# Attention pass of a four-layer graph network: edge weights as columns, segment maxima by scans, head node rescaled

**Trace summary.** How to read it: one execution, slowest core, us unless ns; L and a number is a source line. 1 busy time by engine, 2 the same in 40 slices (tenths; PEclk the granted TensorE clock), 3 DMA queues, 4 the chain that set the end, 5 groups by cost and what they waited for, 6 DMA issues and landing times.

```text
span 9096.3 us, 189355 instructions
## 1 busy us (share of the span) xinstructions
PE 6186.6 (68%) x19234; PEld 4186.8 (46%) x19235; DVE 6214.0 (68%) x24157; ACT 2722.3 (30%) x8287; POOL 6094.0 (67%) x6313
## 2 busy tenths in 40 slices
PE   4777777777555555556266676666567777777776
PEld 2444444446444444445134343334355555555554
DVE  6555555556666666666766666666878888888888
ACT  0000000002222222223333333333235555555554
POOL 5777777772777777775377777777336666666664
PEclk6555555555555555556555555565555555555555
DMA  4334334342333333331111111111021111111111
GB/s 100 94 95 96 95 95 96 94 95 55 81 81 81 82 81 81 81 82 44 37 40 40 40 40 40 40 40 40 9 71 34 34 34 34 34 34 34 34 34 44
DMA packets 905205, 544.18 MB, mean 60 GB/s; under 512 B 746217, under 2 KB 804331, under 8 KB 905036
## 3 DMA queue, kind: packets, MB, share of 16 engines
q0 software_dynamic: 200896, 311.00, 15.7%
q10 hardware_dynamic: 519168, 191.00, 8.0%
q1 hardware_dynamic: 185100, 41.79, 2.3%
HBM read 436.31 MB, written 106.87 MB: 60 GB/s over the span
## 4 chain that ended last, share of the span: by engine, by line
POOL 47%; issue 24%; DVE 12%; PE 8%; DVEq 6%; DMA 1%; POOLq 1%; ACT 0%; ACTq 0%; SPq 0%
POOL gathered_rows L447 47%; PE PS L587 2%; DVE new_max L1102 2%; PE PS L581 2%; DVEq L943 2%; DVE old_max L1096 2%; DVEq L1075 1%; DVE work L1075 1%; DVE work L1107 1%; DVE R L1119 1%; DVE tile_max L1089 1%; PE PS L513 1%; DVEq L939 1%; DVEq L1096 1%; DVEq L1119 1%
## 5 line engine op out<-in xcount | busy, mean ns | idle before, releaser
L447 POOL DMA_INDIRECT gathered_rows<-table,staged_index x6252 | 5988.4, 958 | 2746.7 <-issue 1857.1
L565 PE MATMUL PS<-work 128*128 128x96 f32 (+1 forms) x6656 | 2514.5, 518 | 1547.4 <-ACT work L709 812.0
L565 PEld LDWEIGHTS PS<-work 128*128 128x128 f32 x6656 | 1617.1, 302 | 2444.5 <-DVE work L976 1278.9
L985 DVE TENSOR_TENSOR R<-R,PS 128x96 f32 (+1 forms) x4992 | 1431.9, 287 | 885.6 <-PE PS L565 773.8
L565 PE MATMUL PS<-gathered_rows,work 128*128 x3328 | 937.7, 435 | 501.1 <-ACTq L675 298.5
L565 PEld LDWEIGHTS PS<-gathered_rows,work 128*128 128x128 f32 x3328 | 766.5, 315 | 1019.9 <-issue 1016.5
L955 DVE TENSOR_SCALAR work<-iota,dst_in_block 128x128 f32<-128x128 f32 x3328 | 1013.6, 305 | 316.2 <-issue 295.4
L587 PE MATMUL PS<-gathered_rows,work 128*128 x3328 | 1068.6, 423 | 191.9 <-issue 166.5
L587 PEld LDWEIGHTS PS<-gathered_rows,work 128*128 128x128 f32 x3328 | 855.7, 317 | 463.9 <-issue 453.7
L709 ACT ACTIVATE work<-work 128x96 f32<-128x96 f32 x1664 | 470.3, 283 | 1507.5 <-DVE work L970 1421.8
L970 DVE TENSOR_TENSOR work<-gathered_rows,R 128x96 f32<-128x96 f32 x1664 | 433.0, 260 | 669.3 <-ACTq L675 656.5
(11 more groups left out here) (157 smaller groups left out, 5072.7 us busy)
## 6 DMA issues: line engine op xcount, KB each, us to landing
gathered_rows<-table,staged_index POOLq DMA_INDIRECT x6252, 2.4
edge_products<-R ACTq DMA_DIRECT2D x416, 192.0 KB
R<-edge_products ACTq DMA_DIRECT2D x1664, 48.0 KB
R<-in_eaT ACTq DMA_DIRECT2D x416, 64.0 KB
table<-R SPq DMA_DIRECT2D x21, 672.0 KB, 4.8
staged_index<-src_of_tile SPq DMA_DIRECT2D x784, 4.0 KB
R<-ad_dram SPq DMA_DIRECT2D x1, 6272.0 KB, 19.7
table<-R SPq DMA_DIRECT2D x7, 686.0 KB, 5.9
```

The lines of the kernel that those rows point to most:

```text
L447: pool.indirect_dma_start(ering[L][:, k, 0:W], None, tab[L], bass.IndirectOffsetOnAxis(ap=ib[:, k:k + 1], axis=0)).then_inc(gat[k], 16)
L565: pe.matmul(PS[:, k % 4, 0:W], sel[:, k % 4, :], rhs, start=True, stop=True).then_inc(summed[L], 1)
L985: dve.tensor_tensor(ab, ab, PS[:, k % 4, 0:W], ALU.add).then_inc(added, 1)
```

**Starting point.**

| | before |
|---|---|
| time, median of 3 runs | 9083.72 us |
| time of the profiled execution | 9098.08 us |
| its span | 9096.3 us |
| VectorE busy | 6214.0 us, 68% |
| GpSimd busy | 6094.0 us, 67% |
| TensorE busy | 6186.6 us, 68% |
| ScalarE busy | 2722.3 us, 30% |
| indirect gathers | 6252 of 958 ns, 5988.4 us |
| granted TensorE clock, share of full speed | 0.536 |

**Task.**

```python
h = x @ W
src = concatenate([edge_index[0], loops]); dst = concatenate([edge_index[1], loops])
a_src = h @ att_src;  a_dst = h @ att_dst
e = leaky_relu(a_src[src] + a_dst[dst], 0.2)
m = segment_max(e, dst, N)
e = exp(e - m[dst])
denom = segment_sum(e, dst, N)
alpha = e / (denom[dst] + 1e-16)
out = segment_sum(h[src] * alpha[:, None], dst, N)
return tanh(out + bias)
```

**Modification.** The one-hot matrix is back in the attention pass, and each edge has one weight: a column of 128 numbers scales the gathered rows on ScalarE ahead of the matmul. Sixteen steps form a batch. Per step VectorE makes a turned one-hot matrix in bf16 (with it TensorE brings the destination terms, split in three bf16 parts, to the edges), a one-hot matrix in fp32, and the rescaled addition to the block. Per batch VectorE finds the maxima of the destinations' runs of edges by scans along 16 rows of 128 edges, with TensorE turning small pieces between them, and only the node at a step's head takes a rescale. Ahead of the first pass the kernel builds tables of where runs begin and end and stores them in DRAM. The self-loops, added at the start before, are mixed in at the end by weights of their own. The ring of gathered rows has 64 slots in this pass in place of 32. The diff, cut to its core:

```diff
-SLOTS = (32, 32, 32, 32)
-BEHIND = (1, 1, 1, 4)
+SLOTS = (32, 32, 32, 64)
+COLS = 32
+BEHIND = (1, 1, 1, 12)
+SPAN = 2 * RING
...
+        VECTOR = ("upto", "whole", "break", "start", "run", "kin", "top", "ad", "top_sum", "own_sum", "kin_sum", "logits", "kin_logits",
+                  "shift", "kin_shift", "less", "factor")
+        TURNED = ("as_rows", "last_max", "kin", "top", "rescale")
+        def of_batch(order, name, g, k):
+            return g * (2 * len(order)) + (k // RING * len(order) + order.index(name) + 1)
+        def paced(eng, *stages):
+            top, n = max(s[0] for s in stages), STEPS // SPAN
+            deep = 1 + -(-top // SPAN)
+            def issue(g, first, limit):
+                for lag, fn, every in stages:
+                    c = first - lag
+                    if 0 <= c < limit and c % every == every - 1:
+                        fn(g + c // SPAN, c % SPAN)
+            for i in range(top):
+                issue(0, i, STEPS)
+            with eng.Fori(0, n - deep) as g:
+                for j in range(SPAN):
+                    issue(g, top + j, STEPS)
+            for j in range(deep * SPAN):
+                issue(n - deep, top + j, deep * SPAN)
...
+                    sp.dma_start(wst[:, :], head_dram.broadcast_to([P, SW])).then_inc(s_nbl, 16)
...
+            for c in range(CH):
+                pool.wait_ge(end_mix, (c + 1) * DU)
+                pool.tensor_tensor(H3[:, cut(c), 0:D], H3[:, cut(c), 0:D], bn[:, 2, :].unsqueeze(1).broadcast_to([P, DU, D]), ALU.add)\
+                    .then_inc(end_bias, 1)
...
             def attention_steps():
...
+                def ad_products(g, k):
+                    if k % HALF == 0:
+                        pe.load(slots[0:HALF], block_of_step[:, bass.DynSlice(g * SPAN + k, HALF)])
+                    b = pe.snap(slots[k % HALF], min_val=0, max_val=NB - 1)
+                    o = k % RING * 3
+                    pe.wait_ge(selT_rdy, g * SPAN + (k + 1))
+                    pe.matmul(PS[:, 4 + k // RING, o:o + 3], selT[:, k % 4, :], adS[:, bass.DynSlice(b, 1), :].rearrange("p a f -> p (a f)"),
+                              start=True, stop=True).then_inc(ad_rdy, 1)
...
+                    pe.wait_ge(vec, of_batch(VECTOR, "whole", g, k))
...
+                def carried_column(g, k):
+                    pe.wait_ge(vec, of_batch(VECTOR, "kin", g, k))
+                    pe.matmul(PS[:, 6 + k // RING, P + 32:P + 33], kins, ident[0:1, 0:1], start=True, stop=True).then_inc(turned, 1)
...
                 def sum_tile(g, k):
...
-                pipelined(pe, (10, sum_tile), (3, turn_logits, "pair"), (6, spread_max, "pair"))
+                    pe.wait_ge(sel_rdy, g * SPAN + (3 * STEPS + k + 1))
+                    pe.wait_ge(scaled_rdy, g * SPAN + (k + 1))
+                    pe.matmul(PS[:, k % 4, 0:D + 2], sel[:, k % 4, :], scaled[:, k, :], start=True, stop=True).then_inc(summed[3], 1)
+                paced(pe, (1, ad_products, 1), (30, sum_tile, 1), (1, as_rows, RING), (3, last_row_max, RING), (5, carried_column, RING),
+                      (7, top_columns, RING), (13, spread_rescale, RING))
...
+            act.wait_ge(s_er, 16 * 2 * SCH)
...
+            with nc.allow_non_contiguous_dma(reason="one word per step"):
+                act.dma_start(first_dram[0:SW, :].rearrange("(c p) a -> p c a", p=P), er[:, :, 0:1]).then_inc(s_first, 16)
...
+                act.wait_ge(s_first, 32)
+                act.dma_start(tcol[:, :].bitcast(I32).rearrange("p (c a) -> p c a", a=1), first_dram[1:SW + 1, :].rearrange("(c p) a -> p c a", p=P))\
+                    .then_inc(s_next, 16)
...
+                rows = bounds_dram.rearrange("(c p) e -> p c e", p=P)
+                act.dma_start(rows[:, :, 0:P + 1], starts).then_inc(s_stat, 16)
...
+            act.wait_ge(s_tab, 16 * 3)
...
+            def follow_attention(g, k):
+                if k % GROUP == 0:
+                    tile = act.value_load(t1_of_step[:, bass.DynSlice(g * SPAN + (k + GROUP - 1), 1)], min_val=1, max_val=z.TILES)
+                    act.wait_ge(tiles_in[3], tile)
+                    act.sem_inc(step_ready, GROUP)
+            def slot_rows(regs, k):
+                slot = act.snap(regs[k % HALF], min_val=0, max_val=SLOTS[3] - 1)
+                return ring3[:, bass.DynSlice(slot, 1), :].rearrange("p a f -> p (a f)")
+            def as_column(g, k):
+                if k % HALF == 0:
+                    act.load(sregs[0:HALF], slot64_of_step[:, bass.DynSlice(g * SPAN + k, HALF)])
+                act.copy(asB[:, k // RING, k % RING:k % RING + 1], slot_rows(sregs, k)[:, D + 1:D + 2]).then_inc(as_rdy, 1)
+            def load_dst_rows(step, i):
+                act.dma_start(dstrows[:, i, :, :].rearrange("p k e -> p (k e)"),
+                              dst_dram[bass.DynSlice(step, HALF), :].rearrange("(a k) e -> a (k e)", a=1).broadcast_to([P, HALF * P])).then_inc(dst_in[i], 16)
+            def load_bounds(step, i):
+                act.dma_start(bounds[:, i, :], bounds_dram[bass.DynSlice(step, RING), :]).then_inc(bounds_in[i], 16)
...
+            def next_dst_rows(g, k):
+                if not final(g, k, RING):
+                    act.wait_ge(selT_rdy, g * SPAN + (k + 1))
+                    load_dst_rows(g * SPAN + (k + 1 + HALF), k // HALF % 2)
             def weights(g, k):
...
-            pipelined(act, (0, follow_steps(3)), (0, off_block), (6, rescale), (8, weights, "pair"))
...
+                act.wait_ge(vec, of_batch(VECTOR, "kin_shift", g, k))
+                act.activation(pp[:, k // RING, :], dd, ACT.Exp).then_inc(pp_rdy, 1)
+            def next_bounds(g, k):
+                if not final(g, k, 2 * RING):
+                    load_bounds(g * SPAN + (k + 1 + RING), k // RING)
+            def scale_rows(g, k):
+                if k % HALF == 0:
+                    act.load(sregs[HALF:RING], slot64_of_step[:, bass.DynSlice(g * SPAN + k, HALF)])
+                if k % RING == 0:
+                    act.wait_ge(pp_rdy, g * 2 + (k // RING + 1))
+                act.activation(scaled[:, k, 0:D + 1], slot_rows(sregs[HALF:RING], k)[:, 0:D + 1], ACT.Copy,
+                               scale=pp[:, k // RING, k % RING:k % RING + 1]).then_inc(scaled_rdy, 1)
...
+            paced(act, (0, follow_attention, 1), (0, as_column, 1), (2, next_dst_rows, HALF), (12, weights, RING), (13, next_bounds, RING),
+                  (29, scale_rows, 1))
...
+            for b in range(NB):
+                act.activation(H3[:, b, 0:D], H3[:, b, 0:D], ACT.Copy, scale=ends[:, 1, b:b + 1]).then_inc(end_mix, 1)
...
+            dve.tensor_tensor(starts[:, :, 1:P], er[:, :, 1:P], er[:, :, 0:P - 1], ALU.not_equal)
...
+            dve.wait_ge(s_next, 16)
+            link(dve.tensor_tensor(starts[:, :, P:P + 1], tcol[:, :].bitcast(I32).unsqueeze(2), er[:, :, P - 1:P], ALU.not_equal))
+            link(dve.tensor_scalar(starts, starts, -BIG, None, ALU.mult))
...
+            for c in range(SCH):
+                ins = dve.tensor_tensor_scan(lead[:, c, 1:P], starts[:, c, 1:P], starts[:, c, 1:P], 0.0, ALU.min, ALU.min)
+            link(ins)
+            dve.nop(nofuse=True).then_inc(s_static, 1)
...
             dve.wait_ge(added, add_base)
...
+            dve.memset(carry[:, 1, :], -BIG)
...
+            dve.wait_ge(s_nbl, 16)
+            link(dve.tensor_scalar(wst[:, :], wst[:, :], col[:, 0:1], None, ALU.is_equal))
+            link(dve.memset(A3[:, :, :], 0.0))
+            dve.wait_ge(s_lasts, 16)
+            def turned_one_hot(g, k):
                 if k % HALF == 0:
...
+                    dve.wait_ge(dst_in[k // HALF % 2], g * 32 + (k // RING * 16 + 16))
+                dve.wait_ge(ad_rdy, g * SPAN + (k + 1))
+                dve.tensor_scalar(selT[:, k % 4, :], dstrows[:, k // HALF % 2, k % HALF, :], col[:, 0:1], None, ALU.is_equal).then_inc(selT_rdy, 1)
+            def segment_max(g, k):
+                r = k // RING
+                dve.wait_ge(bounds_in[r], g * 32 + 32)
+                dve.wait_ge(turned, of_batch(TURNED, "as_rows", g, k))
+                dve.tensor_tensor_scan(upto, bounds[:, r, 0:P], PS[0:RING, 6 + r, 0:P], -BIG, ALU.add, ALU.max).then_inc(vec, 1)
+                dve.wait_ge(vec, of_batch(VECTOR, "upto", g, k))
+                dve.tensor_tensor_scan(whole[:, ::-1], bounds[:, r, P:0:-1], upto[:, ::-1], -BIG, ALU.add, ALU.max).then_inc(vec, 1)
+                dve.tensor_tensor(brk, joins[:, r, 0, :], joins[:, r, 1, :], ALU.min).then_inc(vec, 1)
+                dve.tensor_copy(carry[:, r, 0:1], carry[:, 1 - r, RING:RING + 1]).then_inc(vec, 1)
+            def carried_max(g, k):
+                r = k // RING
+                dve.wait_ge(turned, of_batch(TURNED, "last_max", g, k))
+                dve.wait_ge(vec, of_batch(VECTOR, "break", g, k))
+                dve.wait_ge(vec, of_batch(VECTOR, "start", g, k))
```

(127 more changed lines are left out.)

222 lines of the change are left out of this document (99 added, 123 removed).

**Predicted.** The prediction took VectorE to bound the attention pass, with GpSimd's gathers as the floor after the change. It summed 9084 - 295 (pass) + 85 (tables, self-loops) - 20 (broadcast) to about 8855 us, range 8780 to 9000.

**Effect.** Faster: a run takes 3.8% less time than it did.

The changed kernel takes 8746.65 us, the median of three runs (8733.7 to 8746.85), against 9083.72 us before: a ratio of 0.9623, 95% interval 0.9602 to 0.9645, or 337 us less.

The account below looks back on a forecast made before the run.

Parts of the forecast that it names:

- VectorE sets the old pace, and the gathers' pace is the floor, 1959 us: Attention pass before: VectorE takes 1.40 us a step; 1563 gathers at 1.253 us take 1959 us, so at most about 375 gained.
- VectorE would need 1.1 to 1.25 us a step, so the pass would sit partly above the floor, at about 2000 us: Changed attention pass: VectorE's work with register loads takes 1830 to 2080 us, so a pass of about 2000 us was expected.
- The durations that the forecast added: VectorE per step, attention pass: rescaled addition 0.31 us, one-hot 0.31, turned one-hot 0.2 to 0.3, a batch's small instructions 0.25.
- The batch's handoffs might not be covered by the lags: Attention pass: some ten handoffs a batch stall VectorE, 1.5 us a step, ending near 9310 us; slower was given 0.11.
- Register loads: Attention pass, VectorE: included without a size of their own in the 1.1 to 1.25 us a step.
- 32 steps of lag would add a drain of about 40 us after the last gather, on top of the 2000: End of the attention pass: about 40 us of drain makes the pass 2040 us, a gain of about 295.
- 2335 us for the old pass: Attention pass before: 1664 VectorE steps at 1.40 us each take about 2335 us.
- the broadcast of destination terms: Dropped by the change; claimed to give back about 20 us.
- 295 + 20: Forecast savings: about 295 us from the attention pass and about 20 from the dropped broadcast of destination terms.
- The tables ahead of the first pass cost 50 us: Ahead of the first pass: several dependent small transfers, scans and turns cost some 50 us.
- Mixing the self-loops at the end costs 35 us: End of the kernel: 98 scalings on ScalarE cost some 35 us.
- 85 more: Forecast added costs outside the attention pass: tables some 50 us and mixing of self-loops some 35.

**Why the prediction was right on the direction and wrong on the size.**

The main cause: in the attention pass VectorE's own instruction stream, work and register loads together, had held the kernel at 1.404 us a step, and the change shortened that stream enough for the pass to fall to the pace of GpSimd's gathers, one in 1.253 us, 1960 us for 1563 tiles in place of 2318. Leaving out every second gather changed the kernel before by nothing (9083.89 against 9083.88 us) and the changed one by 225 us (to 8521.6 us): the limit moved from VectorE to the gathers. In the kernel before, at full width and at the same granted TensorE clock (0.51), making VectorE's register loads only once brought the step down to 1.252 us and the time to 8830.75 us. With three wide VectorE instructions narrowed as well, the old pass took the same 1959 us between its first and last gather (8702.5 us in all), on its ring of 32 slots and its old lags, though there TensorE's granted clock was higher too (0.63).

Point by point:

- *VectorE sets the old pace, and the gathers' pace is the floor, 1959 us.* Right on both; the gathers took 1959.9 us.
- *VectorE would need 1.1 to 1.25 us a step, so the pass would sit partly above the floor, at about 2000 us.* This step failed: the pass ran at the floor, and with every second gather left out the changed kernel ran at 1.046 us a step, so VectorE needs no more than that. The durations that the forecast added were about right: those of the changed kernel's VectorE rows add up to 943 us in 846 steps, 1.11 us each. But VectorE was busy only 707 us of those 1000, 0.84 us a step, because the recorded durations of neighbouring instructions overlap. In the timeline of the changed kernel (start, duration) an instruction starts before the one ahead of it has ended:

```profile
7029.28 0.27 DVE L1276 TENSOR_SCALAR work<-iota,dst_in_block 128x128 f32<-128x128 f32 x1
7029.47 0.30 DVE L1287 SCALAR_TENSOR_TENSOR R<-R,batch_columns,PS 128x98 f32 x1
7029.70 0.23 DVE L1214 TENSOR_SCALAR work<-R,cols 128x128 bf16<-128x128 bf16 x1
7029.86 0.19 DVE L1244 TENSOR_REDUCE batch_columns<-PS 128x16 f32<-128x48 f32 x1
```

  0.30 us at 7029.47 would end at 7029.77, and the next starts at 7029.70. The trace of before had shown it too: its VectorE rows add up to 1177 us in a stretch in which VectorE was busy 888. The Trainium skill, in "Perfetto Trace Analysis", section "Optimizing Scalar/DVE Operations", says that the data-access overhead of a VectorE or ScalarE instruction is recorded with about twice the time that it keeps the engine busy, since the write-acknowledgement half overlaps with the next instruction. The trace agrees that they overlap: sum and busy time differ by 68 ns an instruction in the changed kernel (3492 instructions) and by 74 ns before (3918). Busy time, in turn, is too low a price: a second one-hot in each step of the changed kernel raised it by 0.16 to 1.00 us a step, and the steps came only every 1.224 us.
- *The batch's handoffs might not be covered by the lags* (named as the way to end slower). They were covered well enough: VectorE's waits for TensorE come to some 270 us of 1000, but in time that it has to spare, and the gathers keep their 1.253 us.
- *Register loads* were in the sum only as a small addition. In the kernel before, making them once was worth 253 us by itself, three quarters of what the change gained; that run also spared one address taken from a register in each step. The changed kernel has one such load every eight steps on VectorE, in place of two, and 4.1 VectorE instructions a step in place of 5.5. How its gain divides between these two was not separated.
- *32 steps of lag would add a drain of about 40 us after the last gather, on top of the 2000.* Somewhat too much: the drain is 30.8 us. The old pass had drained for 43.1 us, as GpSimd had run ahead of VectorE there. The forecast's 2335 us for the old pass already held that drain, as it counted VectorE's steps and not the gathers: 2317.9 us of gathers and 43.1 of drain, less the start, are 2337.5. The start is the 23.5 us that VectorE had stood for the broadcast of destination terms; the forecast put 20 on it, which was sized well. With its start and its drain the pass fell by 370 us, from 2361.0 to 1990.7, where 295 + 20 were forecast.
- *The tables ahead of the first pass cost 50 us.* They cost about 7 us: three traces with the tables reach the attention pass at 6690 to 6702 us, median 6692, and the traces without them at 6683 to 6697, median 6685; the scatter is larger than the difference. VectorE does begin its first pass 41 us later (161.8 against 120.5 us), but GpSimd could fill the 32 slots meanwhile. In the timeline of the changed kernel, GpSimd's 29th and 30th gathers of the first pass, and VectorE's clearing of the accumulator, which opens that pass on VectorE:

```profile
161.40 9.18 POOL L485 DMA_INDIRECT gathered_rows<-table,staged_index  x1 [0.30 <-issue]
170.88 0.94 POOL L485 DMA_INDIRECT gathered_rows<-table,staged_index  x1 [0.30 <-issue]
```

```profile
161.79 7.90 DVE L1137 MEMSET R<- 128x9408 f32 x1 [18.88 <-issue]
```

  GpSimd is still at work without a wait for a slot when VectorE comes. Its own first gather is only 4 us later (124.9 against 120.9 us), and filling the ring takes 32 gathers of 1.253 us, 40 us, so most of VectorE's delay is hidden behind it. In the run with a second one-hot VectorE came at 166.3 us; there the 32 slots were full, and GpSimd waited 12.0 us for one.
- *Mixing the self-loops at the end costs 35 us.* It cost 26: the end after the last addition went from 38.1 to 63.9 us. The scalings are the 98 that were counted, and the additions of the bias wait for them. Of the changed kernel, the last 64 us:

```profile
L897 ACT ACTIVATE R<-R,end_weights 128x96 f32<-128x96 f32 x98 | 26.4, 362 | 2.0 <-DVE end_weights L1308 2.0
L490 POOL TENSOR_TENSOR R<-R,bn_rows 128x1344 f32<-128x1344 f32 x7 | 24.2, 3465 | 44.1 <-ACT R L897 44.1
```

The sum as it came: 370 less for the pass, 26 more at the end, 7 more for the tables, 337 less. As forecast: 295 + 20 less, 85 more, 230 less. Of the 107 us between them 40 are the pass at the gathers' pace in place of 2000 us, 43 the tables, 9 the drain, 9 the end, and 6 the old pass. So VectorE's price was one mis-sized term and the tables another of the same size; both fell to the same side.

**What to carry to other kernels.**

When an engine sets the pace, price its stream by what the trace calls busy plus its "issue" gaps (idle time without a wait that the profile shows), not by adding mean durations (a third above busy time here) and not by busy time alone: making register loads once in the old pass was worth 253 us at full width, narrowing three wide instructions to a column or two only 115. That held for the old pass, where VectorE waited for next to nothing else; in the changed one its other idle time counted too: with a second one-hot a step took 1.224 us, of which VectorE was busy 1.00. A cut to the limiting engine is worth no more than the distance to the next limit, and that can often be read in another stage of the same trace, as the gathers' 1.253 us could. A delay ahead of a ring that is being filled can be hidden (41 us cost about 7 here). And a pace counted in steps of the limiting engine already holds the drain behind the ring, where one counted in gathers does not.

**What the runs showed that was not expected.**

- A clearing by VectorE can hold a gather for its whole length, but not every clearing does. The gather that met the clearing of the accumulator (128x9408, 7.90 us) ahead of the first pass took 9.18 us in place of 0.94 in the changed kernel, and 8.36 us before, where the clearing fell on the first gather. The gather of the changed kernel ends at 170.58 us, 0.89 us after the clearing, about the length of an undisturbed one. The same happened ahead of the second and third pass of both kernels (gathers of 3.67 and 8.78 us after, 3.79 and 9.10 before, each ending about 0.9 us behind a clearing). The Trainium skill, in "SBUF — State Buffer", section "SBUF: two separate sides", says that GpSimd can't write the descriptors of its transfers while a VectorE instruction in a two-port mode holds the port that they share. The trace agrees in form, a full stop and then one gather's length; its section "Who interferes with whom" counts a VectorE instruction with at most one SBUF input as harmless outside those modes. But ahead of the attention pass of the changed kernel a clearing of 128x9604, 8.06 us long, ran from 6686.87 to 6694.93 us beside undisturbed gathers:

```profile
6686.87 8.06 DVE L1207 MEMSET R<- 128x9604 f32 x1 [2.07 <-issue]
```

```profile
6690.14 0.98 POOL L485 DMA_INDIRECT R<-table,staged_index  x1 [109.75 <-DMA table<-R]
6691.43 0.94 POOL L485 DMA_INDIRECT R<-table,staged_index  x1 [0.30 <-issue]
```

  In which mode either clearing, which has no input, ran is not shown, nor what makes them differ.
- Narrowing instructions can turn busy time into idle time. In the old pass the cut to three instructions took VectorE from 888 to 715 us busy in 1000, but the stall at each register load grew from 0.93 or 0.97 us to about 1.5 us, and only 115 us of the kernel's time came of it.
